# First loads, warm-up matmuls and job order of a graph, LSTM and attention kernel

**Profiler page.** One profiled execution on the slowest core, in us unless ns is written; L12 is line 12 of the kernel. 1 busy time (PEld: TensorE's weight loads), 2 busy tenths in 40 slices (PEclk: granted clock), 3 DMA queues, 4 the chain that ended last, 5 costly groups with the idle time before them and its releaser, 6 DMA issues.

```text
span 491.4 us, 7616 instructions
## 1 busy us (share of the span) xinstructions
PE 455.1 (93%) x2522; PEld 392.8 (80%) x2522; DVE 376.8 (77%) x971; ACT 356.2 (72%) x732; POOL 93.9 (19%) x110
## 2 busy tenths in 40 slices
PE   8999999999999999999999997989989979899742
PEld 7787878899988888898988777979867779797332
DVE  2369676768875797889985999698938887997555
ACT  4363599878765989766878986588779976886403
POOL 3262151102313010012333000031330000325003
PEclk9999999999999999999999998899999989899957
DMA  7701003000212100000414000023140000220002
GB/s 226 263 22 45 22 22 87 27 17 24 65 43 66 42 3 0 1 1 23 143 51 125 5 2 0 1 65 108 45 126 5 0 1 1 87 86 2 0 0 85
DMA packets 29530, 23.77 MB, mean 48 GB/s; under 512 B 2562, under 2 KB 25604, under 8 KB 29236
## 3 DMA queue, kind: packets, MB, share of 16 engines
q1 hardware_dynamic: 28340, 20.15, 13.1%
q0 software_dynamic: 1152, 3.15, 2.2%
HBM read 15.95 MB, written 7.34 MB: 47 GB/s over the span
## 4 chain that ended last, share of the span: by engine, by line
PE 66%; DVE 15%; ACT 9%; issue 4%; DMA 3%; POOL 1%; POOLq 0%; SPq 0%; DVEq 0%; ACTq 0%
PE ps L1024 12%; PE ps L1026 11%; PE ps L1025 11%; PE ps L1080 6%; PE ps L1076 6%; PE ps L1077 6%; ACT gates L582 5%; PE ps L1171 2%; DVE stats L859 2%; PE ps L1241 2%; DMA x_in<-x 2%; PE ps L1257 2%; PE ps L1226 1%; DMA res<-adjT 1%; PE ps L1182 1%
## 5 line engine op out<-in xcount | busy, mean ns | idle before, releaser
L582 ACT ACTIVATE gates<-ps,lbias 128x256 f32<-128x256 f32 (+3 forms) x312 | 160.9, 573 | 29.5 <-PE ps L1080 25.9
L1024 PE MATMUL ps<-h_t,wl_s 128*128 128x256 f32 (+3 forms) x240 | 82.0, 342 | 5.5 <-issue 4.0
L1025 PE MATMUL ps<-h_t,wl_s 128*128 128x256 f32 (+3 forms) x240 | 79.9, 333 | 0.0
L1026 PE MATMUL ps<-h_t,wl_s 128*128 128x256 f32 (+3 forms) x240 | 79.7, 332 | 0.0
L540 POOL TENSOR_TENSOR rstd<-rstd,half_c 128x4 f32<-128x4 f32 x32 | 34.0, 1064 | 223.9 <-DVE rstd L865 223.9
L1076 PE MATMUL ps<-rec,wl_s 128*128 128x256 f32 (+3 forms) x192 | 60.2, 320 | 0.9 <-DVE rec L830 0.9
L1077 PE MATMUL ps<-rec,wl_s 128*128 128x256 f32 (+3 forms) x192 | 59.7, 317 | 0.0
L1024 PEld LDWEIGHTS ps<-h_t,wl_s 128*128 128x128 f32 x240 | 46.2, 192 | 12.0 <-issue 5.9
L1080 PE MATMUL ps<-rec,wl_s 128*128 128x256 f32 (+3 forms) x192 | 53.7, 320 | 1.8 <-DVE rec L851 1.7
L660 ACT ACTIVATE gates<-cell 128x512 f32<-128x512 f32 (+2 forms) x88 | 45.7, 526 | 12.7 <-DVE cell L813 11.9
L590 ACT ACTIVATE res<-res,shift,rstd 128x128 f32<-128x128 f32 x108 | 44.5, 484 | 6.8 <-POOL shift L545 6.8
(11 more groups left out here) (183 smaller groups left out, 1025.7 us busy)
## 6 DMA issues: line engine op xcount, KB each, us to landing
x_in<-x SPq DMA_DIRECT2D x16, 256.0 KB, 3.1
res<-x SPq DMA_DIRECT2D x16, 256.0 KB, 3.3
out<-res SPq DMA_DIRECT2D x16, 256.0 KB, 2.5
rows_d<-res SPq DMA_DIRECT2D x12, 256.0 KB, 2.6
res<-adjT SPq DMA_DIRECT2D x4, 256.0 KB, 5.8
gates<-w_ih SPq DMA_DIRECT2D x1, 1024.0 KB, 6.4
gates<-w_hh SPq DMA_DIRECT2D x1, 1024.0 KB, 8.5
res<-consts SPq DMA_DIRECT2D x1, 449.0 KB, 4.0
```

Source lines behind the costliest of these rows:

```text
L582: act.activation(gates[:, s, g, 0:w], gate_bank(p, t, k, i, g)[:, 0:w], ACT.Tanh if g == GG else ACT.Sigmoid, bias=lbias[:, 0, p - 1, g:g ...
L1024: mm(o, l[HI], r[HI], start=start, stop=False)
L1025: mm(o, l[HI], r[LO], start=False, stop=False)
L1026: return mm(o, l[LO], r[HI], start=False, stop=stop)
```

**Starting point.**

| | us |
|---|---|
| median of 3 runs | 493.1 (492.56 to 493.21) |
| profiled execution | 493.16 |
| its span | 491.4 |
| TensorE (PE) busy | 455.1 (93%) |
| VectorE (DVE) busy | 376.8 (77%) |
| ScalarE (ACT) busy | 356.2 (72%) |
| GpSimd (POOL) busy | 93.9 (19%) |

**Computes.**

```python
h = relu(einsum('ts,bsh->bth', adj, x @ Wg0 + bg0))
h = relu(einsum('ts,bsh->bth', adj, h @ Wg1 + bg1))
for p in range(1, 5):                    # windows of p tokens, LSTM of p steps
    wins = h[:, :nw * p, :].reshape(Bv * nw, p, Hd)
    last = _lstm_last(Wih[p - 1], Whh[p - 1], bih[p - 1], bhh[p - 1], wins)
    h = h.at[:, idx, :].set(last.reshape(Bv, nw, Hd))
x = layernorm(x + h)
# then attention over 256 edges (src, dst) with 4 heads, added to x:
e = leaky_relu(Xq[:, src] + Xq[:, dst], 0.2) . a + log(adj[src, dst] + 1e-8)
attn = softmax of e over the edges of one src
Y = segment_sum(attn * Xv[:, dst], src)
x = layernorm(x + Y @ W_out.T)
```

**Modification.** The ring of raw x buffers has three places instead of two. x of the first batch goes ahead of the adjacency in the load queue, the third x ahead of the biases and the fourth ahead of the LSTM weights. The warm-up is 20 matmuls of 512 columns instead of 36 of 128 columns, and the ones that they read are 512 wide. All five job lists are new.

```diff
+XRING = 3
-WARM_START = 36
+WARM_START = 20
-        x_in = sb("x_in", [128, 2, NC, D])
+        x_in = sb("x_in", [128, XRING, NC, D])
...
             def load_x(b, i):
-                if back(b, i, 2):
-                    sp.wait_ge(S["x_ready"], N["x_ready"][str(back(b, i, 2)[0]), back(b, i, 2)[1]])
-                sp.dma_start(x_in[:, b % 2, :, :], x[i, :, b]).then_inc(S[f"ld_x{b % 2}"], 16)
+                if back(b, i, XRING):
+                    sp.wait_ge(S["x_ready"], N["x_ready"][str(back(b, i, XRING)[0]), back(b, i, XRING)[1]])
+                n = (G * i + b) % XRING
+                sp.dma_start(x_in[:, n, :, :], x[i, :, b]).then_inc(S[f"ld_x{n}"], 16)
...
             def first_loads():
-                load_adj(0)
                 load_x(0, 0)
-                for c in range(1, NC):
+                for c in range(NC):
                     load_adj(c)
                 load_x(1, 0)
                 sp.dma_start(w_raw, w_gnn).then_inc(S["ld_w"], 16)
+                load_x(2, 0)
...
+                load_x(3, 0)
                 sp.dma_start(lw_raw[:, 0, :, :], w_ih).then_inc(S["ld_lw"], 16)
                 sp.dma_start(lw_raw[:, 1, :, :], w_hh).then_inc(S["ld_lw"], 16)
-                load_x(2, 0)
-                load_x(3, 0)
...
-            pool.memset(ones_r.bitcast(f32), 1.0).then_inc(S["ones_r"], 1)
+            pool.memset(rec[:, 0, HI, :].bitcast(f32), 1.0).then_inc(S["ones_r"], 1)
...
                     for _ in range(WARM_START):
-                        mm(bank(job)[:, 0:128], ones_r, ones_r, start=True, stop=True)
+                        mm(bank(job), ones_r, rec[:, 0, HI, :], start=True, stop=True)
```

From the list of TensorE, the lines that hold, for the second and third group, the way from the scores (SC) to the broadcast of their attention (AB):

```diff
-    L301@254 3: Y3@6 1: SC@1 2: L300@307 3: Y2@2 1: V1@5 2: L311@4037 1: AB1@1 AB0@6 2: L310@3054 1: MW0@7 MW1@2 2:
...
-    L103@170 L200@246 2: GX0@3 GX1@5 GX3@1 GX2@2 3: L201@476 L210@5142 L211@7605 2: Q0@1 Q1@4 3: L301@237 2: V1@6
-    SC@0 V0@5 3: L300@134 L311@2765 2: AB0@1 AB1@0 3: L310@3276 2: MW0@5 MW1@4 3: L321@1302 2: O1@7 3: L320@6541 2:
...
+    1: SC@1 V0@0 2: L300@625 1: V1@7 3: Y2@3 Y3@4 2: L311@0216 L310@5026 1: AB0@1 AB1@7 MW0@5 MW1@0 2: L321@2617 1:
...
+    GX3@2 GX0@3 GX1@6 3: L201@471 L210@3456 L211@1704 2: Q1@5 Q0@3 3: L301@621 2: SC@7 V0@0 3: L300@453 2: V1@6 3:
+    L311@2105 2: AB0@4 AB1@7 3: L310@3016 L321@5247 2: MW0@3 MW1@0 3: L320@1625 2: O0@4 3: L401@730 2: O2@6 O1@1 3:
```

More of the change, by code:

```diff
@@ L76 @@
 PE_ORDER = """
[L77 to L86, removed]
@@ L87 @@
-    3: Z2@0 2: L200@273 L201@561 1: GX3@4 GX0@7 GX1@3 GX2@2 3: Z3@6 2: L210@5167 L211@5461 1: Q1@3 Q0@7 V0@0 2:
-    L301@254 3: Y3@6 1: SC@1 2: L300@307 3: Y2@2 1: V1@5 2: L311@4037 1: AB1@1 AB0@6 2: L310@3054 1: MW0@7 MW1@2 2:
-    L321@6301 1: O3@5 2: L320@4723 1: O1@6 O2@0 2: L401@157 L400@423 1: O0@6 2: L411@1572 L410@4036 L421@1572
-    L420@4036 N2@5 L431@1720 N0@4 L430@3651 N1@7 3: H2@2 2: N3@0 3: H1@4 H3@6 H0@3 L100@517 L101@024 L102@635
-    L103@170 L200@246 2: GX0@3 GX1@5 GX3@1 GX2@2 3: L201@476 L210@5142 L211@7605 2: Q0@1 Q1@4 3: L301@237 2: V1@6
@@ L92 @@
-    SC@0 V0@5 3: L300@134 L311@2765 2: AB0@1 AB1@0 3: L310@3276 2: MW0@5 MW1@4 3: L321@1302 2: O1@7 3: L320@6541 2:
-    O2@3 O0@0 3: L400@276 L401@541 2: O3@3 3: L411@2670 N1@5 L410@4132 L421@6705 N2@4 N0@1 L420@3670 L431@2513
-    L430@6704 OX1@2 GM0@5167 N3@0 OX0@4 GM1 GM2 OX2@3 GX1 GX3 GX0 GX2 OX3@0 Q0@1 Q1@7 V1@5 V0@6 SC@1 AB0@7 AB1@5
-    MW1@6 MW0@1 O1 O2 O0 O3
+    U0@0 W@12 U1@3 Z0@4 U2@5 Z1@6 Y0@7 U3@0 Y1@1 Z2@2 H0@3 Y2@4 1: U0@6 0: Z3@5 H1@7 Y3@2 H2@0 H3@1 1: U1@4 0:
+    L102@572 1: Z1@3 0: L101@601 L100@457 L103@260 1: Z0@1 0: P@4 L201@573 L200@620 1: U2@5 Y1@7 0: E@36 L210@4025
@@ new lines @@
+    L211@4023 1: U3@6 0: L301@540 L300@231 1: Z3@7 0: LN@6 2: U1@4 0: L311@0523 1: Y3@1 Y0@6 0: L310@7520 L321@3745
+    L320@1206 1: Z2@7 2: Z1@3 0: L400@452 L401@106 2: U0@3 1: Y2@2 0: N1@6 L411@1507 L410@4651 N2@0 L421@7264 N0@5
+    2: U3@1 0: L420@0276 L431@4520 L430@1764 2: Z0@0 1: H1@3 H0@2 0: N3@7 1: H2@1 H3@4 2: Y1@0 Y0@6 1: L100@537
+    L101@214 2: Z3@0 1: L103@365 3: U1@2 1: L102@417 2: Y3@0 0: GX1@3 GX0@6 GX2@5 GX3@2 1: L200@417 2: U2@3 0: Q1@4
+    V1@7 Q0@6 1: L201@215 0: SC@0 2: Z2@7 1: L210@4613 L211@2576 0: V0@0 3: U0@4 0: AB0@1 2: Y2@3 0: AB1@5 1:
@@ new lines @@
+    L301@726 L300@015 0: MW0@7 MW1@2 3: Z0@4 U2@6 1: L311@1530 0: O1@7 1: L310@2461 0: O3@5 1: L321@3074 0: O2@2 1:
+    L320@6150 0: O0@3 3: Z1@7 1: L400@241 L401@650 3: U3@3 1: L410@2145 N1@7 L411@6014 N2@2 L420@5706 N0@1 L421@4257
+    L430@0612 L431@4570 2: H3@6 H1@1 1: N3@2 2: H0@3 H2@4 3: Y1@0 Y0@5 2: L102@762 L100@134 L101@706 3: Z2@2 2:
+    L103@134 L200@607 3: Z3@3 2: L201@416 1: GX1@0 GX3@7 GX0@1 GX2@5 2: L210@4016 L211@7410 1: Q0@6 Q1@2 2: L301@574
+    1: SC@1 V0@0 2: L300@625 1: V1@7 3: Y2@3 Y3@4 2: L311@0216 L310@5026 1: AB0@1 AB1@7 MW0@5 MW1@0 2: L321@2617 1:
@@ new lines @@
+    O0@5 2: L320@0426 1: O1@3 O2@1 2: L401@750 L400@423 1: O3@6 2: L411@7504 L410@1237 N0@0 L421@5426 N1@3 L420@1457
+    L431@2614 L430@5702 N2@6 3: H1@1 2: N3@4 3: H2@7 H3@5 H0@0 L100@236 L101@471 L102@502 L200@364 L103@710 2: GX2@5
+    GX3@2 GX0@3 GX1@6 3: L201@471 L210@3456 L211@1704 2: Q1@5 Q0@3 3: L301@621 2: SC@7 V0@0 3: L300@453 2: V1@6 3:
+    L311@2105 2: AB0@4 AB1@7 3: L310@3016 L321@5247 2: MW0@3 MW1@0 3: L320@1625 2: O0@4 3: L401@730 2: O2@6 O1@1 3:
+    L400@254 2: O3@7 3: L411@3056 L410@2413 L421@0567 N0@4 L420@2315 N2@0 N1@6 L431@7432 L430@1506 OX0@3 GM0@2741
@@ L96 @@
+    N3@5 OX1@0 GM1 OX2@6 GM2 GX0 GX1 GX2 GX3 Q0@5 Q1@2 V0@7 V1@4 SC@1 OX3@5 AB0@2 AB1@7 MW1@4 MW0@1 O0 O2 O1 O3
 """
 ACT_ORDER = """
[L98 to L126, removed]
@@ L127 @@
-    A1 i420 g420 f420 XH1 o420 TC420 A0 XH0 i431 g431 f431 i430 g430 f430 TC431 o430 o431 TC430 A2 XH2 XH3 GX0 GX2
-    Q0 Q1 V1 V0 SC MW1 MW0 F1 F2 F0
+    X0 CA0 CA1 CA2 CA3 X1 U0 W X2 X3 U1 Z0 1: X0 0: U2 Z1 Y0 LW Z2 Y1 1: X1 0: U3 H0 Y2 1: X2 U0 0: Z3 H1 Y3 H2 H3
+    1: U1 0: i102 g102 o102 TC102 i101 g101 R102 o101 i100 g100 o100 TC101 TC100 1: Z1 0: R101 R100 g103 i103 o103
+    i201 g201 o201 1: X3 0: i200 o200 g200 TC103 TC201 TC200 1: U2 0: R201 R103 R200 2: X0 0: i210 g210 f210 o210
@@ new lines @@
+    TC210 i211 g211 f211 1: Y1 0: R210 o211 TC211 1: Z0 0: R211 1: U3 2: X1 0: g301 o301 i301 i300 g300 TC301 o300
+    TC300 R301 LN R300 1: Z3 0: g311 2: X3 0: f311 i311 o311 2: U1 0: TC311 1: Y0 0: R311 1: Y3 0: i310 g310 f310
+    o310 TC310 g321 R310 i321 f321 o321 TC321 g320 R321 i320 f320 o320 TC320 2: Z1 0: o400 R320 o401 i401 g400 g401
+    1: Z2 0: TC401 i400 2: U0 0: TC400 2: X2 0: g411 i411 f411 1: Y2 0: o411 TC411 g410 i410 f410 o410 TC410 g421
+    i421 f421 o421 TC421 A2 2: U3 3: X1 0: g420 i420 f420 o420 TC420 i431 A0 o431 f431 g430 i430 A1 o430 2: Z0 0:
@@ new lines @@
+    f430 g431 1: H1 0: TC430 TC431 1: H0 H2 0: A3 1: H3 2: Y1 Y0 1: g100 i100 i101 TC100 o101 g101 o100 2: Z3 1:
+    TC101 R100 i103 R101 g103 o103 3: U1 1: TC103 i102 g102 o102 0: GX1 1: R103 TC102 0: GX3 GX0 1: R102 i200 o200
+    0: GX2 1: g200 2: Y3 1: TC200 0: Q1 V1 Q0 3: X0 2: U2 1: g201 i201 o201 R200 TC201 2: Z2 1: R201 g210 i210 f210
+    0: SC 1: o210 TC210 g211 3: X3 1: f211 i211 o211 0: V0 1: TC211 R210 3: U0 1: R211 3: X2 1: i301 g301 o301 g300
+    o300 2: Y2 0: MW0 1: i300 0: MW1 1: TC301 TC300 R301 3: Z0 U2 1: R300 i311 g311 f311 o311 TC311 R311 g310 i310
@@ new lines @@
+    f310 o310 0: F1 1: TC310 g321 i321 f321 R310 0: F3 1: TC321 o321 g320 i320 f320 R321 o320 0: F2 1: TC320 i400
+    o400 g400 g401 R320 TC400 3: Z1 0: F0 1: i401 o401 g410 TC401 f410 i410 o410 3: U3 1: TC410 g411 i411 f411 o411
+    TC411 i420 g420 f420 o420 TC420 g421 i421 f421 o421 TC421 i430 g430 f430 o430 A2 i431 o431 TC430 g431 f431 TC431
+    A0 2: H3 1: A1 2: H1 H0 1: A3 2: H2 3: Y1 2: i102 g102 o102 i100 g100 TC102 o100 TC100 R102 o101 R100 g101 i101
+    g103 o103 TC101 3: Y0 2: i103 i200 g200 R101 o200 g201 TC200 i201 1: GX1 2: R200 TC201 1: GX0 GX3 2: o201 TC103
@@ new lines @@
+    i210 R201 R103 f210 g210 o210 1: GX2 3: Z2 2: TC210 i211 g211 f211 R210 o211 1: Q0 Q1 2: TC211 i301 g301 R211 3:
+    Z3 2: TC301 o301 1: V0 2: g300 i300 o300 R301 TC300 1: SC 2: R300 i311 g311 3: Y2 2: o311 f311 3: Y3 1: V1 2:
+    i310 g310 f310 o310 TC311 R311 1: MW0 MW1 2: TC310 i321 g321 f321 R310 o321 TC321 i320 g320 f320 R321 1: F0 2:
+    o320 TC320 i401 g401 o401 i400 R320 TC401 g400 o400 1: F1 2: TC400 i411 f411 g411 o411 g410 TC411 1: F2 2: f410
+    i410 g421 i421 o410 f421 o421 TC410 1: F3 2: TC421 i420 g420 f420 o420 TC420 i431 g431 f431 o431 TC431 g430 i430
@@ new lines @@
+    f430 o430 TC430 A0 3: H1 2: A1 3: H2 2: A2 A3 3: H3 H0 i100 g100 o100 TC100 i101 g101 R100 o101 g102 i102 TC101
+    o102 TC102 i200 g200 o200 R101 R102 i103 g103 TC200 2: GX0 GX1 GX2 3: i201 R200 o201 g201 o103 TC103 TC201 g210
+    R103 R201 f210 i210 o210 2: GX3 3: TC210 i211 g211 f211 R210 o211 2: Q1 Q0 3: TC211 i301 g301 R211 o301 TC301
+    R301 2: V0 3: g300 i300 o300 2: SC 3: f311 g311 TC300 2: V1 3: o311 i311 R300 TC311 R311 i310 g310 f310 o310
```

(68 more changed lines are left out.)

**Outcome.** The edit saved 1.4% of the run time.

The changed kernel takes 486.85 us (median of 4 runs, 484.37 to 488.13), the kernel before in the same comparison 493.15 us. The ratio is 0.9864, with a 95% interval of 0.9819 to 0.9909: by that ratio 6.7 us less (the two medians differ by 6.3 us). The executions of the changed kernel spread over 3.8 us, and their mean granted clock was 0.985 in the fastest, 0.981 at 486.07 us, and 0.976 and 0.978 in the two above 487 us. The profiled execution of the changed kernel took 486.07 us, its span is 484.3 us. TensorE's busy time fell from 455.1 to 449.1 us.

What follows compares the result with a forecast made beforehand. The prediction took TensorE to bound the start and middle, and a chain of short dependent steps the last 40 us. Sum: 493.1 - 3 (start) - 2.5 (attention waits) = 487.6 us, between 483.5 and 491.8 us.

Steps and rivals of the forecast that it cites:

- The start saves 3 us, and that lasts since TensorE is full until 280 us: Start: wide warm-up gives the faster pace near 5.5 us; 3 us saved, lasting because TensorE is full until about 280 us.
- The last part of the adjacency is ready at 11.0 us, and that doesn't move: Start: the adjacency's last low half stays at 11.0 us, so the first aggregation ends near 11.7 instead of 14.45 us.
- The third x no longer stands on the path: Start: the third x, cast at 18.54 us before, no longer sits on the path to the third aggregation at 20.59 us.
- Of the 5.6 us that TensorE waits for attention in the middle, 2.5 us go: Middle: a further projection, and for the second group an LSTM step, between scores and broadcast save 2.5 of 5.6 us.
- The rest of the new order is neutral: Beyond the start and the attention waits, the new order was taken as neutral, with no term in the sum.
- The tail isn't touched: Last 40 us: a chain of short dependent steps that the change hardly reorders; no saving counted there.
- The way to the other side: LSTM steps: TensorE waits 5.6 us for gate activations, more than the start returns, ending near 495 us; chance of slower 0.11.

**Why the prediction was right in its sum and where it was not.**

The main cause of the measured 6.7 us is in two places. The start: with the job lists left as they were but for the order of casting and loading x, the new loads and the wide warm-up made the kernel 2.9 us faster (ratio 0.9942). And the attention of the second group: with one LSTM step put back behind the attention broadcast, the changed kernel lost 4.4 us of its gain (ratio 0.9954 instead of 0.9864). Both together are 7.3 us, within the uncertainty of the ratios (2.2 us on either side for the whole change). In that kernel with the step put back TensorE waited 3.4 us for attention, and the matmuls behind the wait were 0.29 us apart instead of 0.16 us.

- *The start saves 3 us, and that lasts since TensorE is full until 280 us.* Right. The first aggregation ended 3.4 us earlier (11.01 instead of 14.45 us), and at 291 us the changed kernel was still 3.2 us ahead in equal work (the times at which both had done the same share of their matmuls). Most of it is the pace: with the narrow warm-up put back the first aggregation ended 2.6 us later. The faster pace came near 5.5 us, as expected. The Trainium skill, "TensorE: Matmul & The Clock Gate", section "Wait — 56ns, not 53.3ns?", states start-to-start distances of N / 1.2 GHz for the cold array and N / 2.4 GHz plus some 2.5 ns for the warm one (0.427 and 0.216 us at 512 columns). The 0.43 us of the traces agree with it; their 0.23 us lie some 7% above it.
- *The last part of the adjacency is ready at 11.0 us, and that doesn't move.* Wrong by 1 us: it was ready at 10.04 us, as ScalarE and VectorE took the four parts back to back in the new lists. So the first aggregation ended 0.7 us sooner than the expected 11.7 us. With the old lists and the same loads it ended at 12.16 us, after a wait of 0.9 us for the part that these lists split last.
- *The third x no longer stands on the path.* Right: its cast moved from 18.54 to 12.21 us, and the third aggregation started 3.7 us earlier.
- *Of the 5.6 us that TensorE waits for attention in the middle, 2.5 us go.* Right in size: 2.7 us went, all of it in the second group. The projection that the new order puts into the third group's gap saved nothing: the wait there is 2.9 us as before.
- *The rest of the new order is neutral.* This step failed, twice. First, the sum left out what the wait for the second group's attention drew after it. Before, TensorE came out of that wait at 304.15 us and ran at the 1.2 GHz level until 310.6 us; 18 matmuls took 5.3 us there, and at 0.16 us each they take 2.9 us. In the changed kernel the 2.4 us and some 0.5 us at the broadcast are saved too, against a new wait of 1.6 us one job later. Second, the saving was read from TensorE's list alone, and that list alone doesn't bring it: with that LSTM step moved in the kernel before, and nothing else, the kernel became 4.0 us slower (ratio 1.0080), because the step's input was made only behind the softmax, the last of it by VectorE at 305.6 us; in the changed kernel it is there at 297.3 us. With the input made early too, the kernel was level with before (1.0006), and the wait had gone on to the output weights (2.9 us). So the changed lists of VectorE and ScalarE are a part of the cause.
- *The tail isn't touched.* Nearly: 1.4 us of the lead went there, and a new wait of 2.4 us stands ahead of the transposes of the last layer norm.
- *The way to the other side: TensorE waits for gate activations at LSTM steps, as much as for the softmax.* It didn't come: over the whole span its waits ahead of LSTM steps were some 8.0 us before and 6.9 us after. (Its sum, 493.1 - 3 + 5.6, is 495.7 us.)

That the predicted 487.6 us came out within 0.8 us is in part luck. The sum lacked some 2.9 us of the slow stretch and 1.5 us won between 322 and 352 us; on the other side it lacked the new wait of 1.6 us and the 1.4 us lost in the tail.

**What to carry to other kernels.**

A job put into an engine's gap fills it only if its input is made before the gap opens: look on the other engines at when the input is made, and on the next two jobs at whether the wait just moves on. When a wait of some 3 us goes, read the pace of the matmuls behind it too; here the slow stretch cost nearly as much as the wait. Try warm-up matmuls as wide as the work that follows, and read the distance of the first useful matmuls: here 8 us of narrow ones left these 0.43 us apart, and 6.7 us of wide ones 0.23 us.
